# Moving a weight dequantisation from the attention stage to the expert stage, in a kernel of two decoder layers

## The chip, the cores and the metric

One core of a Trainium2 chip runs the whole program. The metric is device microseconds of one execution. TensorE does the matrix products, VectorE, ScalarE and GpSimd work on rows in SBUF, and SyncE (SP) issues most transfers. The kernel before takes 2781.62 us, the median of three runs (2780.09 to 2782.74).

## What is computed

32 sequences of 56 rows of 256 go through two layers. In the first a linear attention over 1500 context rows is followed by a mixture of experts, in the second a softmax attention is followed by a gated feed-forward network whose weights are stored as 4-bit codes.

```python
x = x + tanh(g_xattn[0]) * linear_attention(layernorm(x), ctx)
x = x + tanh(g_ffn[0]) * experts(layernorm(x))            # shared expert + 2 of 8 experts a row
x = x + tanh(g_xattn[1]) * softmax_attention(layernorm(x), ctx)
x = x + tanh(g_ffn[1]) * feed_forward(layernorm(x))       # weights from codes

LUT = [0, .5, 1, 1.5, 2, 3, 4, 6, 0, -.5, -1, -1.5, -2, -3, -4, -6]
def dequant_nvfp4(W_packed, scales, block=32):            # two codes a byte, low one first
    vals = LUT[stack([W_packed & 15, W_packed >> 4 & 15], -1).reshape(N, -1)]
    return (vals.reshape(N, K // block, block) * scales[:, :, None]).reshape(N, K)
```

Only this dequantisation moves. Its result, the weights split into a rounded part and a remainder, goes to two arrays W_hi and W_lo in device memory, which feed_forward loads.

## The kernel before

The program runs its stages one after the other, each as a block in which every engine has an instruction stream of its own and the engines meet by semaphores: a set-up, linear_attention, experts (about 745 to 1094 us of the profile), queries (to 1131), softmax_attention (to 2480) and feed_forward (to the end at 2777).

**Where the dequantisation stands.** softmax_attention runs 32 batches, one sequence each. Four orders written out by hand (TENSOR_ORDER, SCALAR_ORDER, VECTOR_ORDER, GPSIMD_ORDER) say in which order each engine takes its pieces of a batch, one letter a piece. Five of the letters are the dequantisation of one slice of 192 code columns a batch, so that 32 batches make all the weights:
- SP stores the last slice's two parts, 192 KB each, and loads the next slice's codes and scales (load_codes and keep_weights, L1392 to L1401).
- B, VectorE: codes (L1641) takes the low and the high four bits, two integer operations of 192 columns.
- A and N, ScalarE: sign (L1558), one activation, and bend (L1564), two Relus, of 384 columns. The value of a code is a sum of bent lines of its size.
- U and W, GpSimd: halve (L1485), three operations, and value (L1495), six: sums, the product of sign and scale, the value, its rounding to the TensorE type (hi) and the remainder (lo). pass_wait (L1440) puts a one-column operation ahead of some of them.

There is one set of buffers: a slice's parts are overwritten once their stores have landed (w_kept).

**The expert stage** (experts, L669). After the output projection, the layer norm, the router and a ranking of the rows, GpSimd scatters the rows of x with their weights by expert into sorted_x (L792). A list of N = 51 items then runs on all engines: 16 tiles of 112 rows through the shared expert, and between the twelfth and the thirteenth 35 blocks of 128 sorted rows, each through its own expert (items FIRST = 12 to 46). For a block
- SP loads its rows into one of six buffers xb (L754), once the scatter of the block six before has landed, since that scatter reads row numbers in the buffer;
- TensorE turns x (L1048), multiplies for g and u (L1060), turns h of the item before (L1070) and multiplies down (L1078);
- VectorE takes x from its bank (x_turned, L949), makes h = silu(g) * u (product, L957) and the weighted rows y (result, L969), in one of three buffers;
- ScalarE does the SiLU (L811) and the copy of the turned h (L818);
- GpSimd scatters y to its rows in sorted_y (L797):

```python
for b in range(NB):
    pool.wait_ge(y_done, FIRST + b + 1)
    pool.indirect_dma_start(sorted_y[:, :], ...xb[:, b % XB, D + 1:D + 2]..., y[:, b % YB, :], None)
```

After the last block's scatter has landed SP gathers the routed rows (eight transfers into the weights' place) and VectorE adds them to x (add_routed, L977), while the last four tiles pass. The engines' loops over the items stand at L823 (ScalarE), L981 (VectorE) and L1089 (TensorE); each takes the pieces of items i - 2 to i + 1 in a fixed order. The tile xn holds the normed rows of x; nothing reads it once they have been scattered.

## Time and profile before

| | us | |
|---|---|---|
| median of three runs | 2781.62 | 2780.09 to 2782.74 |
| the profiled execution's own time | 2778.7 | |
| its span | 2776.7 | mean granted clock 0.979 |
| TensorE busy | 2626.6 | 95% of the span |
| TensorE's weight loads | 2227.6 | 80% |
| VectorE busy | 1831.1 | 66% |
| GpSimd busy | 1520.6 | 55% |
| ScalarE busy | 1487.1 | 54% |

All durations come from one profiled execution. Busy times are of arithmetic, so that an engine that issues a transfer or waits isn't busy. The ends of TensorE's products are modelled. "L1400" is line 1400 of the kernel; "w_out_hi<-w_turn" says which tile an instruction writes and from which it reads; a bracket at the end of a row of the order of time gives how long the engine had been idle and what released it; SPq and POOLq rows are transfers.

### The profile page before, as it was taken

The numbers are of one execution on the slowest core, as the hardware profiler recorded it, in microseconds if no ns is written. First come the engines' busy times: TensorE is split into PE (matmuls) and PEld (weight loads), VectorE is DVE, ScalarE is ACT, GpSimd is POOL, SyncE is SP. The second block draws the span as 40 slices with busy tenths as digits, with TensorE's granted clock in tenths as the row PEclk, the third lists the DMA queues.
The fourth block names the chain that finished last, engine by engine and source line by source line (L and its number), as shares of the span: only waits on it lengthen the run. The fifth ranks groups of instructions, "written<-read, shape, count | busy, mean of one in ns | idle before, by whom it ended". The sixth has DMA issues, their size and how long they took to land. (4 is left out here: it accounts for less than half of the span.)

```text
span 2776.7 us, 63095 instructions
## 1 busy us (share of the span) xinstructions
PE 2626.6 (95%) x23470; PEld 2227.6 (80%) x23470; DVE 1831.1 (66%) x3075; ACT 1487.1 (54%) x2543; POOL 1520.6 (55%) x1547
## 2 busy tenths in 40 slices
PE   5999999999898997699999999999999999979998
PEld 3999999999765664488888888888888888868998
DVE  4888888888742225466666766666666666655654
ACT  2666666666321221366666666666666666643443
POOL 2988888888532111356556556656656656632322
PEclk9999999999989998799999999999999999999999
DMA  4554454454381112121121122121121112122000
GB/s 122 165 155 145 143 154 143 146 151 143 77 244 52 46 44 67 51 66 52 45 65 63 34 65 63 34 65 63 34 65 63 35 63 64 42 90 99 8 8 14
DMA packets 110936, 225.25 MB, mean 81 GB/s; under 512 B 32800, under 2 KB 81040, under 8 KB 106864
## 3 DMA queue, kind: packets, MB, share of 16 engines
q1 hardware_dynamic: 105536, 215.86, 25.9%
q0 software_dynamic: 3216, 8.29, 0.9%
q8 instruction: 47, 0.77, 0.1%
q10 hardware_dynamic: 2112, 0.12, 0.1%
q14 instruction: 25, 0.20, 0.0%
HBM read 193.24 MB, written 27.33 MB: 79 GB/s over the span
## 5 line engine op out<-in xcount | busy, mean ns | idle before, releaser
L1614 DVE TENSOR_SCALAR_CACHE_REDUCE a_prob<-a_s 112x1500 f32<-112x1500 f32 x256 | 440.3, 1720 | 116.5 <-PE a_s L1723 116.0
L1735 PEld LDWEIGHTS a_p<-ident,a_prob 112*125 112x125 f32 x3072 | 380.2, 188 | 111.8 <-issue 103.2
L1556 ACT COPY a_probT<-a_p 125x448 f32<-125x448 f32 x512 | 248.5, 533 | 375.0 <-PE a_p L1735 375.0
L1735 PE MATMUL a_p<-ident,a_prob 112*125 112x112 f32 x3072 | 445.2, 281 | 2.2 <-ACT a_prob L1549 1.4
L1549 ACT ACTIVATE a_prob<-a_prob,a_mxs 112x1500 f32<-112x1500 f32 x256 | 396.6, 1549 | 65.1 <-DVE a_prob L1614 65.1
L443 POOL TENSOR_TENSOR l_rows_lo<-l_raw,l_rows_hi 125x512 fp32r<-125x512 f32 x192 | 273.5, 1425 | 104.3 <-ACT l_rows_hi L478 104.3
L446 POOL TENSOR_TENSOR l_phik_lo<-l_phif,l_phik_hi 125x512 fp32r<-125x512 f32 x192 | 297.3, 1548 | 11.8 <-ACT l_phik_hi L484 11.8
L542 DVE TENSOR_TENSOR l_ctxT_lo<-l_rawT,l_ctxT_hi 128x500 fp32r<-128x500 f32 x192 | 215.0, 1120 | 94.1 <-ACT l_ctxT_hi L461 94.1
L80 PE MATMUL l_k<-T_Wk_lo,l_ctxT_hi 128*125 128x256 f32 x768 | 224.5, 292 | 36.5 <-DVE l_phif L559 26.7
L80 PE MATMUL a_a<-T_wv_lo,a_ctxT_hi 128*125 128x256 f32 x768 | 231.6, 302 | 0.0
L1453 POOL TENSOR_TENSOR a_ctxT_lo<-a_rawT,a_ctxT_hi 128x1000 fp32r<-128x1000 f32 x96 | 224.1, 2334 | 7.7
L80 PE MATMUL l_g<-l_rows_lo,l_phik_hi 125*128 125x258 f32 x768 | 217.3, 283 | 0.8 <-POOL l_phik_lo L446 0.8
L80 PE MATMUL l_g<-l_rows_hi,l_phik_hi 125*128 125x258 f32 x768 | 217.1, 283 | 0.0
L80 PE MATMUL l_g<-l_rows_hi,l_phik_lo 125*128 125x258 f32 x768 | 216.8, 282 | 0.0
L80 PE MATMUL l_k<-T_Wk_hi,l_ctxT_hi 128*125 128x256 f32 x768 | 216.8, 282 | 0.0
L80 PE MATMUL l_k<-T_Wk_hi,l_ctxT_lo 128*125 128x256 f32 x768 | 216.4, 282 | 0.0
L80 PE MATMUL a_a<-T_wv_hi,a_ctxT_lo 128*125 128x256 f32 x768 | 215.6, 281 | 0.0
L80 PE MATMUL a_a<-T_wv_hi,a_ctxT_hi 128*125 128x256 f32 x768 | 215.3, 280 | 0.0
L491 ACT ACTIVATE l_expk<-l_k 125x512 f32<-125x512 f32 x192 | 115.0, 599 | 173.9 <-PE l_k L80 173.9
L1608 DVE COPY a_val<-a_a 125x512 f32<-125x512 f32 x192 | 132.9, 692 | 112.8 <-PE a_a L80 109.6
L1601 DVE SCALAR_TENSOR_TENSOR a_keyT_lo<-a_a,bk,a_keyT_hi 128x500 fp32r<-128x500 f32 x192 | 141.4, 736 | 70.3 <-ACT a_keyT_hi L1544 70.3
L1621 DVE COPY a_probT<-a_p 125x448 f32<-125x448 f32 x256 | 158.2, 618 | 38.5 <-PE a_p L1735 38.5
(313 smaller groups left out, 6943.7 us busy)
## 6 DMA issues: line engine op xcount, KB each, us to landing
l_rawT<-in_ctxT SPq DMA_DIRECT2D x32, 1500.0 KB, 6.2
a_rawT<-in_ctxT SPq DMA_DIRECT2D x32, 1500.0 KB, 6.8
l_raw<-in_ctx SPq DMA_DIRECT2D x32, 1344.0 KB
e_wall<-in_L_ffn_w_gate_up SPq DMA_DIRECT2D x8, 1024.0 KB
W_hi<-w_out_hi SPq DMA_DIRECT2D x32, 192.0 KB, 6.6
W_lo<-w_out_lo SPq DMA_DIRECT2D x32, 192.0 KB, 6.4
l_raw<-in_ctx SPq DMA_DIRECT2D x32, 156.0 KB
e_xb<-sorted_x SPq DMA_DIRECT2D x35, 129.0 KB, 2.1
```

Source lines behind the costliest of these rows:

```text
L80: mm = pe.matmul(out, lhs, rhs, start=(start and n == 0 and m == 0), stop=(stop and n == len(pairs) - 1 and m == 2))
L443: pool.tensor_tensor(rows.lo[:, sl, 0:D], raw[u][:, sl, :], rows.hi[:, sl, 0:D].bitcast(F32), ALU.subtract).then_inc(rows_lo, 1)
L446: pool.tensor_tensor(flat(phik.lo[:, sl, :]), phif[:, g % 2, :], flat(phik.hi[:, sl, :]).bitcast(F32), ALU.subtract).then_inc(phi_lo, 1)
L542: dve.tensor_tensor(ctxT.lo[:, :, cols], rawT[u][:, :, cols], ctxT.hi[:, :, cols].bitcast(F32), ALU.subtract).then_inc(t_lo, 1)
L1453: pool.tensor_tensor(ctxT.lo[:, :, cols], rawT[:, :, cols], ctxT.hi[:, :, cols].bitcast(F32), ALU.subtract).then_inc(c_lo[g], 1)
L1549: act.activation(prob[j % 2][:, :], prob[j % 2][:, :], ACT.Exp, bias=mxs[:, j:j + 1], scale=-1.0, accum_out=lsum[:, j:j + 1]).then_inc(exp ...
L1556: act.copy(p_target(j, f), p_source(i)).then_inc(p_read[i], 1)
L1601: dve.scalar_tensor_tensor(out=keys(w).lo, in0=a_bank[i][:, 0:GW], scalar=key_bias(w), in1=keys(w).hi.bitcast(F32), op0=ALU.add, op1=ALU.s ...
L1608: dve.tensor_copy(val[:, g * CP:(g + 1) * CP, :, :], a_bank[i][0:CH, :].rearrange("p (c q e) -> p c q e", c=CP, q=PAIRS)).then_inc(a_read[ ...
L1614: dve.tensor_scalar(prob[j % 2][:, :].rearrange("p (g n) -> p g n", g=KG), s_bank[0:TT, :, 0:GW], 1.0, None, ALU.mult, ALU.min, accum_out= ...
L1621: dve.tensor_copy(p_target(j, f), p_source(i)).then_inc(p_read[i], 1)
L1735: mm = pe.transpose(p_bank[i][0:CH, q * TT:(q + 1) * TT], prob[j % 2][:, ch * CH:(ch + 1) * CH], K["ident"][0:TT, 0:TT])
```

## The change

The dequantisation leaves softmax_attention, with its buffers, its semaphores and its five letters, and runs in experts, again as 32 slices of 192 code columns. SP's loop of batches in the attention loses its special first and last batch.

In experts a slice belongs to every item from 14 on but each seventh (SLICES), the last one to item 50. Its buffers lie over xn, after the rows have been scattered; the four 384-column tiles that are written out come in two sets, taken in turn. The three bias constants are set at the stage's start. Per slice
- ScalarE, after the item's SiLU, waits for the four code parts, issues the load of the next codes, waits for the stores of the slice two before, and does four activations (bend); after the copy of the turned h of the item it issues the stores of the slice before (keep_weights) once GpSimd has made it, and the load of the next scales; at its end it waits for all stores;
- VectorE does four integer operations (codes) for the next item's slice at the end of an item, and one product of two inputs, sign times scale (factor), after the item's h;
- GpSimd adds, adds, multiplies, rounds and subtracts (dequantise). Its loop now runs over items, with the scatter of the block three items back ahead of the item's slice.

```diff
+        w_at = lambda n, m: xn_all[:, :, :].rearrange("p t d -> p (t d)")[:, n * WJ:(n + m) * WJ]
+        w_pair = lambda n: w_at(n, 2).rearrange("p (h n) -> p h n", h=2)
+        w_codes, w_scale = c.sb("w_codes", [P, WJ], I32), w_at(0, 1)
+        w_size, w_sign = w_pair(1).bitcast(I32), w_pair(3).bitcast(I32)
+        w_mag, w_four, w_six, w_factor = ([w_pair(5 + 8 * u + 2 * n) for u in range(2)] for n in range(4))
+        w_out = [Parts(w_four[u].bitcast(F32R), w_mag[u].bitcast(F32R)) for u in range(2)]
+        w_bias = {v: c.sb(f"w_bias{n}", [P, 1]) for n, v in enumerate((-4.0, -12.0, 0.5))}
...
+        SLICES = [i for i in range(W_FIRST, N) if (i - W_FIRST) % 7 < 6]
...
-            for b in range(NB):
-                pool.wait_ge(y_done, FIRST + b + 1)
-                pool.indirect_dma_start(sorted_y[:, :], bass.IndirectOffsetOnAxis(ap=xb[:, b % XB, D + 1:D + 2].bitcast(I32), axis=0),
-                                        y[:, b % YB, :], None).then_inc(y_out[b % YB], 16)
+            def dequantise(s):
+                u = s % 2
+                mag, hi = w_mag[u], w_out[u].hi
+                pool.wait_ge(w_bent, 4 * s + 3)
+                pool.tensor_tensor(mag[:, :, :], mag[:, :, :], w_four[u][:, :, :], ALU.add).then_inc(w_sum, 1)
+                pool.wait_ge(w_sum, 3 * s + 1)
+                pool.wait_ge(w_bent, 4 * s + 4)
+                pool.tensor_tensor(mag[:, :, :], mag[:, :, :], w_six[u][:, :, :], ALU.add).then_inc(w_sum, 1)
+                pool.wait_ge(w_sum, 3 * s + 2)
+                pool.wait_ge(w_scaled, s + 1)
+                pool.tensor_tensor(mag[:, :, :], mag[:, :, :], w_factor[u][:, :, :], ALU.mult).then_inc(w_sum, 1)
+                pool.wait_ge(w_sum, 3 * s + 3)
+                pool.tensor_copy(hi[:, :, :], mag[:, :, :]).then_inc(w_made, 1)
+                pool.wait_ge(w_made, 2 * s + 1)
+                pool.tensor_tensor(w_out[u].lo[:, :, :], mag[:, :, :], hi[:, :, :].bitcast(F32), ALU.subtract).then_inc(w_made, 1)
+            for i in range(FIRST, N + 2):
+                b = i - FIRST - 3
+                if 0 <= b < NB:
+                    pool.wait_ge(y_done, FIRST + b + 1)
+                    pool.indirect_dma_start(sorted_y[:, :], bass.IndirectOffsetOnAxis(ap=xb[:, b % XB, D + 1:D + 2].bitcast(I32), axis=0),
+                                            y[:, b % YB, :], None).then_inc(y_out[b % YB], 16)
+                if i in SLICES:
+                    dequantise(slice_of(i))
...
+            def load_codes(s):
+                act.dma_start(w_codes[:, :], a["codes"][:, slice_at(s)]).then_inc(w_in, 16)
+            def load_scales(s):
+                if s:
+                    act.wait_ge(w_scaled, s)
+                act.dma_start(w_scale[:, :], a["code_scales"][:, slice_at(s)]).then_inc(w_scaled_in, 16)
+            def bend(s):
+                u = s % 2
+                act.wait_ge(w_bits, 4 * (s + 1))
+                if s + 1 < B:
+                    load_codes(s + 1)
+                if s >= 2:
+                    act.wait_ge(w_kept[u], 32 * (s // 2))
+                act.activation(w_factor[u][:, :, :], w_sign[:, :, :], ACT.Identity, scale=-0.125, bias=w_bias[0.5][:, :]).then_inc(w_bent, 1)
+                act.copy(w_mag[u][:, :, :], w_size[:, :, :]).then_inc(w_bent, 1)
+                act.activation(w_four[u][:, :, :], w_size[:, :, :], ACT.Relu, bias=w_bias[-4.0][:, :]).then_inc(w_bent, 1)
+                act.activation(w_six[u][:, :, :], w_size[:, :, :], ACT.Relu, scale=2.0, bias=w_bias[-12.0][:, :]).then_inc(w_bent, 1)
+            def keep_weights(s):
+                act.wait_ge(w_made, 2 * (s + 1))
+                act.dma_start(K["W_hi"][:, :, slice_at(s)], w_out[s % 2].hi[:, :, :].bitcast(F32)).then_inc(w_kept[s % 2], 16)
+                act.dma_start(K["W_lo"][:, :, slice_at(s)], w_out[s % 2].lo[:, :, :].bitcast(F32)).then_inc(w_kept[s % 2], 16)
...
+                if i == FIRST:
+                    for r in range(2):
+                        act.wait_ge(scattered[r], 16 * NT)
+                    load_codes(0)
+                    load_scales(0)
+                if i in SLICES:
+                    bend(slice_of(i))
                 if i >= 1:
                     turned(i - 1)
+                if i - 1 in SLICES:
+                    keep_weights(slice_of(i - 1))
+                if i in SLICES and slice_of(i) + 1 < B:
+                    load_scales(slice_of(i) + 1)
+            for u in range(2):
+                act.wait_ge(w_kept[u], 16 * B)
...
+            def codes(s):
+                dve.wait_ge(w_in, 16 * (s + 1))
+                if s:
+                    dve.wait_ge(w_bent, 4 * s)
+                dve.tensor_scalar(w_size[:, 0, :], w_codes[:, :], 7, None, ALU.bitwise_and).then_inc(w_bits, 1)
+                dve.tensor_scalar(w_size[:, 1, :], w_codes[:, :], 4, 7, ALU.logical_shift_right, ALU.bitwise_and).then_inc(w_bits, 1)
+                dve.tensor_scalar(w_sign[:, 0, :], w_codes[:, :], 8, None, ALU.bitwise_and).then_inc(w_bits, 1)
+                dve.tensor_scalar(w_sign[:, 1, :], w_codes[:, :], 4, 8, ALU.logical_shift_right, ALU.bitwise_and).then_inc(w_bits, 1)
+            def factor(s):
+                dve.wait_ge(w_scaled_in, 16 * (s + 1))
+                dve.wait_ge(w_bent, 4 * s + 1)
+                now = w_factor[s % 2]
+                dve.tensor_tensor(now[:, :, :], now[:, :, :], w_scale[:, :].unsqueeze(1).to_broadcast([P, 2, WJ]), ALU.mult).then_inc(w_scaled, 1)
...
                     x_turned(i + 1)
                 if i < N:
                     product(i)
+                if i in SLICES:
+                    factor(slice_of(i))
                 if i >= 2:
                     result(i - 2)
+                if i + 1 in SLICES:
+                    codes(slice_of(i + 1))
...
-    "K11 A P00 P01 E1 "
...
-            def load_codes(b):
-                sp.dma_start(w_codes[:, :], a["codes"][:, bass.ds(b * WJ, WJ)]).then_inc(w_in, 16)
-                sp.dma_start(w_scale[:, :], a["code_scales"][:, bass.ds(b * WJ, WJ)]).then_inc(w_in, 16)
-            def keep_weights(b):
-                sp.wait_ge(w_made, 2 * (b + 1))
-                sp.dma_start(K["W_hi"][:, :, bass.ds(b * WJ, WJ)], w_out.hi[:, :, :].bitcast(F32)).then_inc(w_kept, 16)
-                sp.dma_start(K["W_lo"][:, :, bass.ds(b * WJ, WJ)], w_out.lo[:, :, :].bitcast(F32)).then_inc(w_kept, 16)
...
-                if not first:
-                    keep_weights(b - 1)
-                    load_codes(b)
...
-            def halve(b):
-                pool.wait_ge(w_bits, 2 * (b + 1))
-                pool.wait_ge(w_signed, b + 1)
-                pass_wait()
-                pool.tensor_scalar(w_half[:, :, :], w_nib[:, :, :], 0.5, 0.0, ALU.mult, ALU.add).then_inc(w_part, 1)
-                pool.tensor_scalar(w_turn[:, :, :], w_sign[:, :, :], 2.0, -2.0, ALU.mult, ALU.add).then_inc(w_part, 1)
-                pool.wait_ge(w_part, 2 * (b + 1))
-                pool.tensor_tensor(w_half[:, :, :], w_half[:, :, :], w_turn[:, :, :], ALU.add).then_inc(w_halved, 1)
-            def value(b):
-                pool.wait_ge(w_bent, 2 * (b + 1))
-                pool.tensor_tensor(w_four[:, :, :], w_four[:, :, :], w_half[:, :, :], ALU.add).then_inc(w_step, 1)
-                pool.wait_ge(w_in, 32 * (b + 1))
-                pool.tensor_tensor(w_sign[:, :, :], w_sign[:, :, :], w_scale[:, :].unsqueeze(1).to_broadcast([P, 2, WJ]),
-                                   ALU.mult).then_inc(w_step, 1)
-                pool.wait_ge(w_step, 3 * b + 2)
-                pool.tensor_tensor(w_four[:, :, :], w_four[:, :, :], w_six[:, :, :], ALU.add).then_inc(w_step, 1)
-                pool.wait_ge(w_step, 3 * b + 3)
-                wait(pool, w_kept, 32 * b)
-                pool.tensor_tensor(w_turn[:, :, :], w_four[:, :, :], w_sign[:, :, :], ALU.mult).then_inc(w_valued, 1)
-                pool.wait_ge(w_valued, b + 1)
-                pass_wait()
-                pool.tensor_copy(w_out.hi[:, :, :], w_turn[:, :, :]).then_inc(w_made, 1)
-                pool.wait_ge(w_made, 2 * b + 1)
-                pool.tensor_tensor(w_out.lo[:, :, :], w_turn[:, :, :], w_out.hi[:, :, :].bitcast(F32), ALU.subtract).then_inc(w_made, 1)
...
-            def sign(b):
-                act.wait_ge(w_bits, 2 * (b + 1))
-                wait(act, w_made, 2 * b)
-                act.activation(w_sign[:, :, :], w_nib[:, :, :], ACT.Sign, scale=-1.0, bias=w_bias[7.5][:, :]).then_inc(w_signed, 1)
-            def bend(b):
-                act.wait_ge(w_halved, b + 1)
-                wait(act, w_made, 2 * b)
-                act.activation(w_four[:, :, :], w_half[:, :, :], ACT.Relu, bias=w_bias[-2.0][:, :]).then_inc(w_bent, 1)
-                act.activation(w_six[:, :, :], w_half[:, :, :], ACT.Relu, scale=2.0, bias=w_bias[-6.0][:, :]).then_inc(w_bent, 1)
...
-            def codes(b):
-                dve.wait_ge(w_in, 32 * (b + 1))
-                wait(dve, w_halved, b)
-                dve.tensor_scalar(w_nib[:, 0, :], w_codes[:, :], 15, None, ALU.bitwise_and).then_inc(w_bits, 1)
-                dve.tensor_scalar(w_nib[:, 1, :], w_codes[:, :], 4, 15, ALU.logical_shift_right, ALU.bitwise_and).then_inc(w_bits, 1)
...
```

## Rows read from the trace of the kernel before

**Rows 1.** Busy us (instructions) by stretch: PE, PEld, DVE, ACT, POOL; clock, DMA.

```profile
1774.00:1815.20 41.20, 41.20 (x484) 34.47 (x476) 28.48 (x46) 26.13 (x43) 24.27 (x30) 1.00 0.18 54
902.60:914.24 11.64, 11.64 (x45) 7.22 (x44) 3.01 (x6) 2.37 (x4) 1.92 (x2) 1.00 0.15 45
```

**Rows 2.** PE's waits from 1157 to 2480: us in total, times, longest.

```profile
PE a_p L1735 <- ACT a_prob L1549: 1.4, 2, 0.7
```

**Rows 3.** Order of time, attention's start: start, us, instruction, [idle before <-releaser].

```profile
1141.08 0.19 POOL L1442 TENSOR_TENSOR a_free<-a_one 128x1 f32<-128x1 f32 x1 [7.53 <-DMA a_rawT<-in_ctxT]
```

**Rows 4.** Order of time: two blocks of the expert stage.

```profile
902.60 0.38 PE L1048 MATMUL e_d<-ident,e_xb 128*128 128x128 f32 x2
...
903.56 0.96 POOL L797 DMA_INDIRECT sorted_y<-e_y,e_xb  x1 [4.86 <-DVE e_y L969]
...
904.74 0.60 ACT L811 ACTIVATE e_sil<-e_g 128x512 f32<-128x512 f32 x1 [3.08 <-PE e_g L1060]
...
906.51 0.69 DVE L957 TENSOR_TENSOR e_h<-e_sil,e_u 128x512 f32<-128x512 f32 x1 [2.89 <-issue]
...
912.08 0.60 PE L1070 MATMUL e_d<-ident,e_h 128*128 128x128 f32 x4
...
914.24 0.38 PE L1048 MATMUL e_d<-ident,e_xb 128*128 128x128 f32 x2
```

**Rows 5.** Transfers: a weight slice's write; blocks in, rows out.

```profile
L1400 SPq DMA_DIRECT2D W_hi<-w_out_hi x32: 560/637/662, 1190.5 to 2455.8; - x32
...
DMA to landing us min/median/max: 2.3/6.6/6.8
...
e_xb<-sorted_x SPq DMA_DIRECT2D x35, 129.0 KB, 2.1
...
sorted_y<-e_y,e_xb POOLq DMA_INDIRECT x35, 2.4
```

**Rows 6.** Tile w_nib: count, ns least, median, most.

```profile
L1645 DVE TENSOR_SCALAR w_nib<-w_codes x32: 227/229/255, 1159.5 to 2436.8; 128x192 int32<-128x192 int32 x32
L1646 DVE TENSOR_SCALAR w_nib<-w_codes x32: 251/254/255, 1159.6 to 2436.9; 128x192 int32<-128x192 int32 x32
```

**Rows 7.** Lines of the first stage, where VectorE and GpSimd meet.

```profile
L542 DVE TENSOR_TENSOR l_ctxT_lo<-l_rawT,l_ctxT_hi x192: 665/1022/1775, 62.6 to 722.4; 128x500 fp32r<-128x500 f32 x192
...
L548 DVE TENSOR_SCALAR l_expk<-l_expk x192: 361/908/1537, 66.9 to 727.7; 125x512 f32<-125x512 f32 x192
...
L446 POOL TENSOR_TENSOR l_phik_lo<-l_phif,l_phik_hi x192: 1271/1722/1770, 70.6 to 731.8; 125x512 fp32r<-125x512 f32 x192
...
L443 POOL TENSOR_TENSOR l_rows_lo<-l_raw,l_rows_hi x192: 1267/1457/1726, 69.3 to 730.5; 125x512 fp32r<-125x512 f32 x192
```

**Rows 8.** ScalarE: two activations in time; SiLU's table loads.

```profile
2448.63 0.60 ACT L1568 ACTIVATE w_four<-w_half,w_bias 128x384 f32<-128x384 f32 x1
2449.14 0.60 ACT L1569 ACTIVATE w_six<-w_half,w_bias 128x384 f32<-128x384 f32 x1
...
L811 ACT ACT_TABLE_LOAD  x1: 1283/1283/1283, 781.1 to 781.1; - x1
```

**Rows 9.** Order of time: GpSimd in one dequantisation.

```profile
2451.86 1.01 POOL L1503 TENSOR_TENSOR w_four<-w_four,w_six 128x384 f32<-128x384 f32 x1
2452.96 1.02 POOL L1506 TENSOR_TENSOR w_turn<-w_four,w_sign 128x384 f32<-128x384 f32 x1
...
2454.77 1.01 POOL L1511 TENSOR_TENSOR w_out_lo<-w_turn,w_out_hi 128x384 fp32r<-128x384 f32 x1
```

**Rows 10.** Order of time: a scatter that followed another.

```profile
837.50 0.94 POOL L792 DMA_INDIRECT sorted_x<-e_xn,e_posi  x1 [0.30 <-issue]
```

**Rows 11.** Order of time: end of the expert stage.

```profile
1066.08 0.96 POOL L797 DMA_INDIRECT sorted_y<-e_y,e_xb  x1 [4.64 <-DVE e_y L969]
1071.64 0.96 POOL L797 DMA_INDIRECT sorted_y<-e_y,e_xb  x1 [4.60 <-DVE e_y L969]
...
1080.51 2.48 DVE L977 TENSOR_TENSOR x<-x,e_wall 112x1024 f32<-112x1024 f32 x2 [3.60 <-DMA e_wall<-sorted_y]
```

52 lines of the change are left out of this document (18 added, 34 removed).

## Prediction

> **What bounds the kernel now.** I read first the busy time by stretch, then TensorE's waits, then the order of time inside one expert block. In the attention stage, where the dequantisation stands now, TensorE is busy 41.20 of the 41.20 us of a batch, at full granted clock, while VectorE has 28.5, ScalarE 26.1 and GpSimd 24.3 [rows 1]. From the first batch to the end of that stage TensorE's list of waits has five entries, the largest 1.4 us in all [rows 2]. The dequantisation lies on three engines that have a third of their time free. So it costs nothing where it is, and taking it out can give nothing back but a part of those few us. The start of the stage offers nothing either: GpSimd waits 7.53 us there for the first context [rows 3], and the three small bias settings and two loads that leave that place lie beside this wait.
>
> The expert stage is bound by TensorE too. A block takes 5.82 us ((914.24 - 902.60)/2) [rows 4]: x turned, g, u, h turned, down, and again; TensorE is busy all 11.64 us of two such blocks, VectorE 3.01 (three operations a block), ScalarE 2.37 (SiLU 0.60 and a copy of 0.59), GpSimd 1.92 (one scatter a block) [rows 1, 4]. What can delay TensorE has slack. The product h is ready at 907.20 and is turned at 912.08: 4.9 us [rows 4]. The scatter of block b starts at 903.56 and frees the buffer for block b+6, whose x is turned at 914.24: 10.68 us [rows 4]. Of these, 2.4 go into the scatter's landing and 2.1 into the load's [rows 5]. So a scatter may start 6.2 us later than today before TensorE waits for it. This is the number on which everything turns, because the change puts a slice ahead of each such scatter on GpSimd.
>
> **What leaves.** Two VectorE, three ScalarE and nine GpSimd instructions of a batch with two short fillers, four transfers on SP. Cover: TensorE, as above. Gain taken: 0; bounds: 0 to about 4 us, the five entries of [rows 2] all gone.
>
> **What comes, per slice; 32 slices, six in every seven iterations of 5.82 us (40.74 us a group).**
>
> *VectorE*: four int32 operations of 0.23 to 0.25, 0.96 in all [rows 6], and one two-input product of 384 columns. A two-input operation of 500 columns takes 0.665 alone [rows 7], by columns 0.51; I take 0.55. With its own 1.5 that is 3.0 of 5.82. Behind the waiting codes stand the eviction of x and the next product; x is wanted an iteration later, so both are hidden.
>
> *ScalarE*: four activations at a spacing of 0.51, the last 0.60: 2.13 [rows 8]. Four transfers are issued on its queue; today's issue of such a write takes 0.64 [rows 5], so about 2.5. With its own 1.19 this is 5.8 if issue and arithmetic don't overlap, 3.3 if they do. It fits either way, but just. Where its queue waits for GpSimd's two parts, the loads of scales and the next SiLU stand behind; they have the 4.9 us of slack. Identity and Relu now run between SiLUs. The trace shows one table load for 51 SiLUs with 51 copies among them [rows 8] and no Relu beside a SiLU, so the price lies between 0 and two loads of 1.28 a slice, which ScalarE could not hide. I take 0, as the rows of the copy are nearest. The Trainium skill (ScalarE: Activation LUTs, Table sets: the hidden batching unit) says that relu, copy and identity are filler in every set; by that the sum stays, and no run shows it yet.
>
> *GpSimd*, the one that decides: add, add, multiply, round, subtract. From today's rows, start to start, the second add to the end of the last subtract takes 3.92 and a wait-bound operation 1.10 [rows 9]. In the 3.92 stands a filler like that of [rows 3], 0.19 long; the next operation starts before its end, so that I count 0.13: 3.92 - 0.13 + 1.10 = 4.89. The scatter costs 0.94 + 0.30 = 1.24 [rows 10]. So 6.13 an iteration against 5.82: it falls back 0.31 each time and catches up in the seventh, since 6 x 6.13 + 1.24 = 38.0 of 40.74.
>
> *The port.* The new VectorE operations read and write SBUF while GpSimd does. In the first stage the same two engines do that: GpSimd's L446 takes 1.27 at best and 1.72 in the median, beside a VectorE operation that takes 0.665 alone; L443 1.27 and 1.46, beside one of 0.361 [rows 7]. So GpSimd pays the other's length less about 0.2 (0.45 and 0.19). For a slice: 0.55 - 0.2 plus 4 x 0.04, together 0.5 us. Bounds: 0, if they happen not to meet, and 1.51, the whole VectorE time. I take 0.5, as these rows are the same engines on the same kind of operands. GpSimd then needs 6.63 an iteration and falls back 0.81.
>
> *The delay of the scatter.* SiLU starts at 904.74; the third activation ends at 904.74 + 0.60 + 1.02 + 0.60 = 906.96. The slice ends at 907.0 + 5.39 = 912.4; the scatter that was due at 903.56 + 5.82 = 909.38 is 3.0 late. Five slices on: 3.0 + 5 x 0.81 = 7.05, that is 0.85 over the slack of 6.2. The slice's two writes of 192 KB start when GpSimd turns to the scatter, on the same transfer engines; they land in 2.3 at best and 6.6 behind a 1500 KB load [rows 5]. For the scatter's and the load's landings beside them I add 0.5 (bounds 0 and 4.3, the difference of those two). TensorE then waits 1.35 us in a group. Loads behind late scatters stand in four groups, as there are 35 blocks: 5.4 us.
>
> *The end of the stage.* The routed rows are gathered when the last scatter has landed, and VectorE's tail starts with the gather [rows 11]. The last scatter but one, due 5.6 before 1071.64, is 7.05 late; the last one follows 1.24 behind, at 1074.3 instead of 1071.64: 2.7 us. The last slice's product, 0.55, stands inside that tail. Its weights are written by then: the tail still has over 9 us to go.
>
> Sum: 5.4 + 2.7 + 0.55 = 8.6 us. The profiled execution took 2778.7 for a span of 2776.7; the median of the runs, 2781.62, is 2.9 above it. I add the sum to the median: 2790.2 us. A measurement here can tell about 0.2%, 5.6 us.
>
> **The rivals.**
>
> *The slack takes it all (same).* If the engines' operations seldom meet, GpSimd's slice is 4.89. The first scatter is 2.5 late, the sixth 2.5 + 5 x 0.31 = 4.1, under 6.2, and the last scatter of all (1066.1 + 4.1 + 1.24 = 1071.4) isn't late. The point from which it holds: the sixth scatter's lateness and the longer landings stay under 6.2 together. Left is 0.55 in the tail: 2782.2 us. For it: GpSimd's operations on 384 columns hardly vary today (1.00 to 1.02 in [rows 9]). Against: VectorE's operations then mostly read PSUM.
>
> *ScalarE's writes set the pace (slower).* A slice may only overwrite its set when the writes of two slices before have landed. If ScalarE issues them only behind its arithmetic, a round is 0.64 issue, the second write's landing, 2.13, and 0.59 for the copy. With 4.45 for the landing (between 2.3 and 6.6) that is 7.8 against 5.82: 12 us late over six slices, 5.8 given back by the seventh iteration, 6.2 x 5 - 4.9 of slack = 26 us: 2808. At 2.3 it is 5.66 and costs nothing; at 6.6 it would be some 90 us. For it: the median. Against: in attention the writes queue behind 1500 KB, which the expert stage doesn't load.
>
> *The port goes to one engine whole (slower).* If GpSimd pays VectorE's full 1.51 a slice, it needs 7.64 an iteration. The first scatter is 4.0 late, the sixth 4.0 + 5 x 1.82 = 13.1; 6.9 of wait in four groups, 8.8 at the end and 0.55: 37 us, 2818.6. For it: VectorE's own operations there stretch from 0.36 to as much as 1.54 [rows 7], as if they stood outside a closed door. Against: the same rows give GpSimd's share as length less 0.2. The Trainium skill (SBUF — State Buffer, SBUF: two separate sides) states this as a rule: whichever of the two starts first holds the shared port pair for its whole instruction and the other blocks. The rows of the first stage agree with it in kind.
>
> *Faster.* A gain over 5.6 us is more than all the waits of [rows 2]. It would need stalls inside TensorE's busy time, whose ends are modelled: 0.2 us of a batch of 41.20 [rows 1] lost to the dequantisation's traffic would be 6.4 us in 32, and with only the slack case's cost 2776. Nothing in the rows speaks for it, but they could not show it.
>
> **How the numbers follow.** Forecast 0.39, with a range of its own of 2785 to 2797 from the bounds 0 and 1 us of landing and 0.4 to 0.75 of port; the slack takes it 0.33; ScalarE's writes 0.11; the port whole 0.10; faster 0.07. Slower by over 0.2% (above 2787.2): 0.33 of the forecast's 0.39, and both slow rivals: 0.54. Within 0.2%: 0.33 + 0.06 = 0.39. Faster: 0.07. The range goes from 2781, where the slack case begins, to 2812, which holds half of the two slow rivals; outside are the gain (0.07) and the upper half of those (0.10), under 0.2.
>
> **What would show it.** In the changed profile: 41.20 a batch in attention, unchanged; blocks of 5.82 in the first iterations of a group and TensorE waiting for a load of x near the end of it; scatters 3 us late behind a group's first slice and about 7 behind its sixth; GpSimd's operations over 1.0 where VectorE's product meets them; one table load in the stage; the gather about 8 us later than today. Wrong in kind would be: batches under 41.2 (attention did pay for the dequantisation), TensorE waiting for h or its turned copy (ScalarE or VectorE set the pace), or no wait at all in the blocks.

## The result and the profile after

The changed kernel takes 2787.32 us (median of 20 runs, 2785.35 to 2790.35), the kernel before 2781.1 in the same series (20 runs, 2776.95 to 2785.37). The ratio is 1.0022 with a 95% interval of 1.0015 to 1.0029: slower by some 6 us (4 to 8), where 2790.2 had been forecast.

I cut the expert stage at four instants that both traces have: the first SiLU, the turn of block 6's x, the turn of block 34's x (28 blocks later) and the end of the last add of routed rows. The first fence gives the busy time by stretch of the kernel before, the second that of the changed one (columns: length, TensorE, its weight loads, VectorE, ScalarE, GpSimd, granted clock, share and GB/s of the transfers), with a stretch of the attention as in [rows 1] behind it.

```profile
783.71:885.14 101.43, 94.45 (x332) 53.71 (x332) 33.95 (x92) 18.88 (x33) 33.15 (x38) 0.95 0.47 165
885.14:1048.10 162.96, 162.96 (x617) 101.04 (x616) 42.10 (x84) 33.12 (x56) 26.85 (x28) 1.00 0.15 45
1048.10:1093.30 45.20, 38.23 (x143) 22.96 (x141) 18.52 (x24) 7.47 (x13) 4.79 (x5) 1.00 0.37 96
```

```profile
785.79:887.27 101.48, 94.45 (x332) 53.63 (x332) 41.06 (x107) 24.43 (x45) 43.46 (x49) 0.95 0.49 168
887.27:1051.96 164.69, 163.92 (x617) 100.99 (x616) 104.99 (x204) 78.24 (x152) 144.61 (x149) 1.00 0.44 132
1051.96:1100.08 48.12, 39.92 (x143) 23.90 (x141) 31.54 (x50) 17.09 (x33) 34.82 (x35) 0.96 0.56 166
...
1774.00:1815.20 41.20, 41.20 (x475) 34.39 (x475) 28.16 (x44) 24.68 (x39) 16.49 (x20) 1.00 0.11 40
```

The first stretch is as it was, the 28 blocks take 1.73 us more, the end of the stage 2.92 more: 4.65 in all. In the blocks GpSimd went from 26.85 to 144.61 us of work, that is 88% of the stretch. In the attention GpSimd fell from 24.27 to 16.49 us in a stretch of 41.20 [rows 1], and TensorE is busy all of it as before: what left has given nothing back.

The profiled execution of the changed kernel has a span of 2785.7, 9.0 over the one before. Of this, 2.1 lie ahead of the first SiLU and are there already in the linear attention, which the change doesn't touch; 2.8 lie in the attention and are no part of the price either, since seven of the runs below take no longer there than the kernel before, with the same attention as the changed kernel (last section).

**The blocks.** First block 5's result y in the kernel before; its scatter is in [rows 4]. Then the order of time of the changed kernel, first group of six slices: the result y of blocks 0 and 5, the scatters of blocks 0, 5 and 6, three turns of x, the middle one of which, block 11's, needs block 5's scatter, and the g behind the first two.

```profile
902.80 0.48 DVE L969 TENSOR_SCALAR e_y<-e_d,e_xb 128x256 f32<-128x256 f32 x1 [1.42 <-PE e_d L1078]
```

```profile
875.84 0.48 DVE L1045 TENSOR_SCALAR e_y<-e_d,e_xb 128x256 f32<-128x256 f32 x1 [0.36 <-PE e_d L1175]
879.39 1.04 POOL L831 DMA_INDIRECT sorted_y<-e_y,e_xb  x1 [0.16 <-issue]
...
904.94 0.48 DVE L1045 TENSOR_SCALAR e_y<-e_d,e_xb 128x256 f32<-128x256 f32 x1 [0.95 <-PE e_d L1175]
...
910.55 0.38 PE L1145 MATMUL e_d<-ident,e_xb 128*128 128x128 f32 x2
...
910.77 1.93 PE L1157 MATMUL e_g<-e_wall,e_xT 128*128 x4
911.01 1.03 POOL L831 DMA_INDIRECT sorted_y<-e_y,e_xb  x1 [0.15 <-issue]
912.35 0.97 POOL L831 DMA_INDIRECT sorted_y<-e_y,e_xb  x1 [0.30 <-issue]
...
916.43 0.38 PE L1145 MATMUL e_d<-ident,e_xb 128*128 128x128 f32 x2
...
916.98 1.98 PE L1157 MATMUL e_g<-e_wall,e_xT 128*128 x4 [0.17 <-issue]
...
922.68 0.38 PE L1145 MATMUL e_d<-ident,e_xb 128*128 128x128 f32 x2
```

y of block 0 is ready at 876.32 and scattered at 879.39, 3.07 later, that of block 5 at 905.42 and 911.01, 5.59 later; before it was 0.28 each time (903.28 to 903.56 [rows 4]). By the prediction's measure they are 2.8 and 5.3 late. From 911.01 it is 5.42 to the turn at 916.43. That turn stands 5.88 behind the one before and the next one 6.25 behind it, where 5.82 are due: 0.06 and 0.43 are lost.

Yet no turn waits for its load here. TensorE's waits from 880 to 1060 us have one entry (what it waited for, us in total, times, longest), and the load of block 11 has landed before its turn:

```profile
PE e_g L1157 <- issue: 0.8, 3, 0.4
```

```profile
L768 SPq DMA_DIRECT2D e_xb<-sorted_x x1: 320/320/320, 913.8 to 913.8; - x1
...
DMA to landing us min/median/max: 2.2/2.2/2.2
```

It starts at 913.84 and lands 2.25 later, 0.34 before the turn at 916.43. What comes late is the g behind the turn: it starts 0.55 after it instead of 0.22 (910.77 behind 910.55), and the bracket names TensorE's own issue. TensorE's instruction stream runs ahead of its products, and it has to pass the wait for the load before it fetches the place of the next weights (L1182) and issues the turn and the g. Here that fetch stands at 916.1, just behind the landing and 0.3 ahead of the turn; for the next turn, whose load came in time, it stands 3.6 ahead. So a late load takes away the lead. Six loads of the 28 blocks land less than 0.77 us ahead of their turn: those of the blocks 10, 11, 23, 25, 31 and 32, by 0.71, 0.34, 0.12, 0.69, 0.73 and 0.29. The turn behind each of these comes 0.06, 0.43, 0.65, 0.09, 0.03 and 0.47 late, so that lead and loss add up to 0.76 to 0.78 each time. They lie in three places, with 0.49 us lost in the first, 0.74 in the second and 0.50 in the third, together 1.73.

**VectorE and GpSimd beside each other.** Lines of the changed kernel (ns least, median, most): GpSimd's second add and product, VectorE's third integer operation and its product of two inputs; and ScalarE's table loads.

```profile
L818 POOL TENSOR_TENSOR e_xn<-e_xn x32: 992/1072/1205, 875.1 to 1085.5; 128x384 f32<-128x384 f32 x32
L821 POOL TENSOR_TENSOR e_xn<-e_xn x32: 994/1062/1117, 876.4 to 1090.1; 128x384 f32<-128x384 f32 x32
...
L1054 DVE TENSOR_SCALAR e_xn<-w_codes x32: 246/1048/1058, 870.8 to 1081.5; 128x192 int32<-128x192 int32 x32
L1062 DVE TENSOR_TENSOR e_xn<-e_xn x32: 549/824/1835, 874.3 to 1089.4; 128x384 f32<-128x384 f32 x32
...
L847 ACT ACT_TABLE_LOAD  x1: 1283/1283/1283, 783.3 to 783.3; - x1
```

GpSimd's add pays 0.07 (0.996 in the median without VectorE's part, run 7), VectorE's third integer operation 0.80: 0.25 becomes 1.05, about the length of the add beside it. The other three have medians of 0.25 to 0.32. And one table load stands in the stage, so Identity, Relu and the copy between SiLUs cost none.

**The end of the stage.** First the kernel before, h of the last tile, its turn and product on TensorE and the last add (its first add is in [rows 11]), then the changed kernel with its last scatter, the gather and the first add as well.

```profile
1083.03 0.69 DVE L957 TENSOR_TENSOR e_h<-e_sil,e_u 112x512 f32<-112x512 f32 x1
...
1083.77 0.60 PE L1070 MATMUL e_d<-ident,e_h 112*128 112x112 f32 x4 [1.83 <-DVE e_h L957]
...
1084.26 1.95 PE L1078 MATMUL e_d<-e_wall,e_hT 128*112 128x256 f32 x8
...
1090.82 2.48 DVE L977 TENSOR_TENSOR x<-x,e_wall 112x1024 f32<-112x1024 f32 x2
```

```profile
1076.60 0.97 POOL L831 DMA_INDIRECT sorted_y<-e_y,e_xb  x1 [0.30 <-issue]
...
1079.56 3.88 SPq L774 DMA_DIRECT2D e_wall<-sorted_y  x8
...
1085.61 3.19 DVE L1070 TENSOR_TENSOR x<-x,e_wall 112x1024 f32<-112x1024 f32 x2 [2.87 <-DMA e_wall<-sorted_y]
...
1088.83 0.69 DVE L1033 TENSOR_TENSOR e_h<-e_sil,e_u 112x512 f32<-112x512 f32 x1
...
1089.57 0.86 PE L1167 MATMUL e_d<-ident,e_h 112*128 112x112 f32 x4 [3.77 <-DVE e_h L1033]
...
1090.53 3.26 PE L1175 MATMUL e_d<-e_wall,e_hT 128*112 128x256 f32 x8
...
1097.59 2.49 DVE L1070 TENSOR_TENSOR x<-x,e_wall 112x1024 f32<-112x1024 f32 x2
```

Counted from the turn of block 34's x, the last scatter starts 24.64 behind instead of 23.54, the gather 27.60 instead of 26.0. The first pair of adds then takes 3.19 instead of 2.48, beside GpSimd's last slice. h of the last tile stands behind that pair on VectorE, so TensorE is idle 3.77 us, not 1.83, and the eight products that follow take 3.26, not 1.95: the granted clock of this stretch is 0.96 instead of 1.00, and 0.50, the half level of 1.2 GHz, from 1089.8 to 1093.2, where those products stand. VectorE waits for them in turn.

### The profile page after: what moved, and what is told of

Its sections match the earlier page's. It is cut to its first block and busy times, and to the rows that moved or that the text cites. A ratio compares the mean times of both kernels' runs of the same rounds, so it can differ in the third digit from the quotient of the medians.

```text
span 2785.7 us, 62598 instructions
## 1 busy us (share of the span) xinstructions
PE 2635.4 (95%) x23470; PEld 2232.7 (80%) x23470; DVE 1902.0 (68%) x3171; ACT 1501.6 (54%) x2575; POOL 1430.6 (51%) x1355
## 5 line engine op out<-in xcount | busy, mean ns | idle before, releaser
L1510 POOL TENSOR_TENSOR a_free<-a_one 128x1 f32<-128x1 f32 x96 | 18.5, 193 | 496.1 <-PE a_a L80 488.7
```

## The experiments

The theory: two places cost the time, late scatters in the blocks and the stage's end, both because GpSimd needs 6.3 us an item for slice and scatter ((911.01 - 879.39) / 5) while TensorE needs 5.82. Rivals were the stores' traffic, ScalarE or VectorE as the new bound, and a change in the attention. Most whole times differ by less here than their intervals are wide, so the stretches decide. In the table "blocks" and "end" are the second and third stretch from above, and "gather" is the time from the turn of block 34's x to the first gather. Lateness in the expectations is counted from y's end (0.28 in the kernel before). Each stretch comes from one profiled execution. The blocks' code is the same in the changed kernel and in the runs 3 and 11, and they lose 1.73, 1.43 and 2.84 us there, so a difference of less than about 1 us in the blocks of a run with late scatters shows nothing. Edits are shown against the changed kernel, in their main lines.

| run | blocks | gather | end | ratio to before (95%) |
|---|---|---|---|---|
| before | 162.96 | 26.00 | 45.21 | |
| changed | 164.69 | 27.60 | 48.12 | 1.0022 (1.0015 to 1.0029) |
| 1 stores only | 162.96 | 26.00 | 44.52 | 1.0007 (0.9998 to 1.0016) |
| 2 nine buffers of x | 162.96 | 27.81 | 48.35 | 1.0019 (1.0009 to 1.0028) |
| 3 no last two slices | 164.39 | 27.83 | 47.74 | 1.0019 (1.0010 to 1.0029) |
| 4 scatter inside the slice | 162.96 | 27.94 | 48.81 | 1.0017 (1.0008 to 1.0026) |
| 5 nine buffers, early slices | 163.87 | 27.93 | 48.36 | 1.0009 (1.0000 to 1.0018) |
| 6 as 5, scatter inside | 164.36 | 28.07 | 47.64 | 1.0016 (1.0007 to 1.0025) |
| 7 no VectorE part | 162.95 | 26.02 | 49.38 | one run, 2783.96 us |
| 8 stores at the end | 163.75 | 27.40 | 48.11 | one run, 2825.73 us |
| 9 first add on VectorE | 162.96 | 26.12 | 49.01 | one run, 2785.09 us |
| 10 as 9, early slices | 162.96 | 26.00 | 44.67 | 0.9996 (0.9987 to 1.0005) |
| 11 last product first | 165.80 | 27.93 | 49.35 | 1.0014 (1.0005 to 1.0024) |
| 12 scatter behind | 220.86 | 35.22 | 56.97 | 1.0267 (1.0250 to 1.0284) |

**1. The stores alone.**

```diff
-                if i in SLICES:
-                    dequantise(slice_of(i))
...
-                act.wait_ge(w_made, 2 * (s + 1))
+                act.wait_ge(w_made, 4)
...
-                if i in SLICES:
-                    bend(slice_of(i))
...
-                if i in SLICES:
-                    factor(slice_of(i))
...
-                if i + 1 in SLICES:
-                    codes(slice_of(i + 1))
```

> Leaves out all arithmetic of the dequantisation and the loads of codes and scales: the 32 pairs of stores alone remain in the expert stage, from sets filled once with a constant (so the feed-forward weights are that constant). Theory (GpSimd's late scatters and VectorE's tail cost the time): the scatters start when y is ready, so from the turn of block 6's x to that of block 34 it takes 162.96 us as before (164.69 in the changed kernel), from there to the end of the last add of routed rows 45.2 as before (48.1 changed). Attention batches stay at 41.25. Time about 1.4 us over before, ratio 1.0005. Rival (the stores' traffic delays the scatters' and loads' landings): over 164 us for the 28 blocks, and a ratio of 1.001 or more. Second rival (attention's own change gains): a ratio under 0.999.

The blocks are those of before, and the end is 0.7 us shorter, which shows how far it varies by itself. So 64 stores of 192 KB on the same transfer engines cost nothing that can be seen without the arithmetic, and nothing is gained or lost in the attention. The second rival falls. The first falls for stores at these times: here a store is issued 2.5 us ahead of a scatter, in the changed kernel mostly within 0.2 us of one, and run 8 comes back to it.

**2. Nine buffers of x.**

```diff
-XB, YB = 6, 3
+XB, YB = 9, 3
```

> The changed kernel with nine buffers for a block's x instead of six, so that a scatter may be three blocks (17.5 us) later before a load waits for it. Theory: the waits inside the blocks go, 162.96 us for the 28 blocks instead of 164.69; the end stays at 48.1, as the last scatter is as late as it was; ratio to before 1.0016. Rival (VectorE's or ScalarE's new work, or the stores' traffic, makes TensorE wait for h, its copy or its own operands): 164.7 us for the 28 blocks, ratio 1.0022.

The 28 blocks are back at 162.96, with scatters as late as in the changed kernel (3.07 to 5.59 behind y in the first group). What cost 1.73 was the wait of the loads for buffers, not VectorE, ScalarE or the stores. The end stays.

**3. No arithmetic in the last two slices.**

```diff
+        MADE = 30
+        makes = lambda i: i in SLICES and slice_of(i) < MADE
...
-                if i in SLICES:
+                if makes(i):
                     dequantise(slice_of(i))
```

> The changed kernel without the arithmetic of the last two of the 32 slices, those of the items 49 and 50 (their stores repeat the two slices before). Theory: VectorE's tail sets the end; its first two adds of routed rows go back from 3.19 to 2.48 us and the product of two inputs between them goes, so the stretch from the turn of block 34's x to the last add's end falls from 48.1 to about 46.2; what is left over 45.2 is the gather's lateness. The 28 blocks stay at 164.7. Ratio to before 1.0015. Rival (the lateness of the gather alone sets the end): 48.1 stays, ratio 1.0022.

A miss: 47.74, not 46.2. The trace of this run, in order of time:

```profile
1086.10 2.48 DVE L1072 TENSOR_TENSOR x<-x,e_wall 112x1024 f32<-112x1024 f32 x2 [5.33 <-DMA e_wall<-sorted_y]
...
1089.36 0.60 PE L1169 MATMUL e_d<-ident,e_h 112*128 112x112 f32 x4 [3.56 <-DVE e_h L1035]
...
1089.84 3.55 PE L1177 MATMUL e_d<-e_wall,e_hT 128*112 128x256 f32 x8
```

The pair takes 2.48 again, as expected. But the gather is 1.8 late, h is late with it, TensorE's pause is 3.56 and its products take 3.55 at the half clock. A late gather is enough by itself to lose 2.5 us.

**4. The scatter inside the slice.**

```diff
-                b = i - FIRST - 3
+                b = i - FIRST - 2
...
+                scatter(b)
                 pool.wait_ge(w_sum, 3 * s + 2)
```

> The changed kernel with the scatter of a block one item earlier, between the second add and the product of the slice on GpSimd, not behind the whole slice. Theory: the scatters start about 2 us earlier (1 late behind a group's first slice, 3.5 behind the sixth), under the slack of 5.4, so the 28 blocks take 162.96 us; the last scatter stands behind no slice and the gather starts on time, so the end falls from 48.1 to about 46.9; ratio to before 1.0012. Rival (it is the sum of GpSimd's work a group, not the place of the scatter): 164.7 and 48.1 stay, ratio 1.0022.

The place of the scatter decides, as the theory has it for the blocks: it starts 0.3 to 2.3 behind y in the first group, and 162.96 returns. The end was missed: counted from the turn of block 34's x, y of that block comes 0.3 later (23.57 instead of 23.27), its scatter still stands behind a slice that runs until 24.97, and the gather is late by 1.9.

**5 and 6. Early slices.**

```diff
-        FIRST, W_FIRST = 12, 14
+        FIRST, W_FIRST = 12, 13
...
-        SLICES = [i for i in range(W_FIRST, N) if (i - W_FIRST) % 7 < 6]
+        SLICES = [i for i in range(W_FIRST, N) if (i - W_FIRST) % 12 < 11][:32]
```

> The changed kernel with nine buffers for a block's x, and the 32 slices one item earlier and closer together (items 13 to 46, eleven in every twelve), so that no slice stands in the last four items. Theory (late scatters and what the last two slices do to the tail are the whole loss): within a run of eleven slices the scatters fall back to about 8 us late, but nine buffers take that, so the 28 blocks take 162.96 us; the last scatter and the gather are on time (26.0 us behind the turn of block 34's x), the adds of routed rows take 2.48 a pair, TensorE keeps its full clock in the tail, and the end takes 45.2 as before the change. Ratio to before 1.000. Rival (something else of the new work costs the rest): the end stays over 47 or the ratio over 1.0015.

> As the run with nine buffers and early slices, and the scatter one item earlier between a slice's second add and its product. Theory: scatters at most 3 late, blocks 162.96, end 45.2, ratio 1.000: nothing is left that it could gain over the run without it, as those waits are gone already. Rival (late scatters also cost where no load waits for them): 1 us or more better than that run.

Both missed. With nine buffers no load waits, but in the run without the scatter inside the lateness stops growing at 7.5 behind y, since y itself then comes some 6.3 apart, at GpSimd's pace. ScalarE's waits in run 5 (waiter, what it waited for, us in total, times, longest) and one of them in order of time:

```profile
ACT e_xn L873 <- DMA W_lo<-e_xn: 18.7, 18, 1.6
```

```profile
1050.24 0.61 ACT L873 ACTIVATE e_xn<-e_xn,w_bias 128x384 f32<-128x384 int32 x1 [1.01 <-DMA W_lo<-e_xn]
```

That is the wait that the prediction priced as a rival: a slice may not overwrite its set before the stores of two slices back have landed. In the changed kernel the same wait comes to 0.9 us in all, in run 6 to 10.4 in 23 times. By these waits, with eleven slices in a row GpSimd never catches up, its late parts make late stores, those hold ScalarE, and ScalarE's next SiLU and copy are late. Block 34's y comes 2 us later and the gather with it. No run removed this wait alone, so this chain is read and not tested.

**7. Without VectorE's part.**

```diff
-                if i in SLICES:
+                if i in SLICES[:2]:
                     factor(slice_of(i))
...
-                if i + 1 in SLICES:
+                if i + 1 in SLICES[:2]:
                     codes(slice_of(i + 1))
```

> The changed kernel without VectorE's part of the dequantisation from the third slice on (four integer operations and the product of two inputs; the loads of codes and scales go with them; the weights are wrong by that). Theory (VectorE's operations hold GpSimd up a little): GpSimd's operations take 1.00, 0.50 and 1.00 throughout, it falls back 0.31 an item, the sixth scatter of a group is some 4.4 late instead of 5.6, the 28 blocks take 162.96 instead of 164.69. Rival (GpSimd's pace is its own): 5.6 late and 164.7 stay.

As expected in the blocks: GpSimd's second add has a median of 0.996 instead of 1.072, the sixth scatter of the first group starts 4.30 behind y, not 5.59, and no time is lost. The end got worse although the gather was on time. In its order of time the first pair of adds and GpSimd's last slice stand side by side:

```profile
1082.11 3.70 DVE L1070 TENSOR_TENSOR x<-x,e_wall 112x1024 f32<-112x1024 f32 x2 [3.64 <-DMA e_wall<-sorted_y]
1082.87 1.85 POOL L818 TENSOR_TENSOR e_xn<-e_xn 128x384 f32<-128x384 f32 x1
```

3.70 instead of 2.48 for VectorE's pair, 1.85 instead of 1.00 for GpSimd's add: when both want it, both pay. So the last slices are enough by themselves as well.

**8. The stores at the end of the stage.**

```diff
-                if i - 1 in SLICES:
-                    keep_weights(slice_of(i - 1))
...
+            for s in range(B):
+                keep_weights(s)
```

> The changed kernel with all 64 stores moved from the items to the end of the expert stage, from the two sets as they then are (the weights are wrong by that, and the stage's end is some 40 us longer, which says nothing). Theory (the stores lengthen the landings of the scatters and loads): the scatters stay up to 5.6 late, but the 5.4 us between a late scatter and the turn of the x that waits for it shrink to about 4.7, so that TensorE hardly waits: 163.2 us or less for the 28 blocks. Rival (the landings don't depend on the stores): 164.7 stays, with 5.4 between scatter and turn.

Between the two: 163.75, with two of the three places left. Block 5's scatter and the turn that needs it are still 5.36 apart, but the expectation was wrong to go by that: the turn doesn't wait, so this distance is only the 10.68 us of before less the scatter's lateness. The landings themselves are a little shorter (scatter to landing, median by the list of transfers, 2.8 us with the stores and 2.6 without; 2.4 in [rows 5], and 2.4 in run 1, with all the stores). So the stores make at most half of the 0.4 by which the scatters land later. What hangs on it here, 0.94 of 1.73 us, is less than the blocks differ between executions of the same code, so that the stores' share stays open.

**9 and 10. The first addition on VectorE, and the slices early.**

```diff
-                pool.tensor_tensor(mag[:, :, :], mag[:, :, :], w_four[u][:, :, :], ALU.add).then_inc(w_sum, 1)
...
+                dve.wait_ge(w_bent, 4 * s + 3)
+                dve.tensor_tensor(w_mag[s % 2][:, :, :], w_mag[s % 2][:, :, :], w_four[s % 2][:, :, :], ALU.add).then_inc(w_scaled, 1)
```

and in run 10, with six buffers as in the changed kernel, also

```diff
-        FIRST, W_FIRST = 12, 14
+        FIRST, W_FIRST = 12, 13
...
-        SLICES = [i for i in range(W_FIRST, N) if (i - W_FIRST) % 7 < 6]
+        SLICES = [i for i in range(W_FIRST, N)][:32]
```

> The changed kernel with the first of a slice's two additions on VectorE, behind the product of two inputs, instead of on GpSimd. Theory (GpSimd's slice and scatter of 6.3 us an item against 5.82 is what makes the scatters fall back): with 5.2 us GpSimd keeps up, the scatters stay some 2.5 late through a group instead of up to 5.6, the 28 blocks take 162.96 us, the last scatter is on time; the two slices in the tail still meet VectorE's adds there, so the end stays at 47 or more. Rival (the lateness only goes to VectorE): TensorE waits for h or the result, over 163.5 for the 28 blocks.

> The same addition on VectorE, and the 32 slices in the items 13 to 44 without a pause. Theory: GpSimd keeps up without the seventh item, so neither blocks nor tail lose anything: 162.96 and 45.2 us, the gather 26.0 behind the turn of block 34's x, ratio to before 1.000. Rival (something else in the new work costs time): a ratio over 1.001 with one of the three stretches longer.

These settle it. In run 9 every scatter behind a slice starts 3.0 to 3.2 behind y, the last one on time, the blocks are back and the end is not, with two slices still in it. In run 10 no slice is left there. Its stretch of 28 blocks, GpSimd's first operation of one slice, and the last scatter, gather and last add:

```profile
887.68:1050.64 162.96, 162.96 (x618) 100.89 (x616) 111.20 (x252) 84.15 (x168) 130.56 (x141) 1.00 0.50 147
```

```profile
968.96 0.99 POOL L816 TENSOR_TENSOR e_xn<-e_xn 128x384 f32<-128x384 f32 x1 [0.77 <-DVE e_xn L1061]
...
1074.18 0.96 POOL L828 DMA_INDIRECT sorted_y<-e_y,e_xb  x1 [4.60 <-DVE e_y L1042]
...
1076.64 4.36 SPq L774 DMA_DIRECT2D e_wall<-sorted_y  x8
...
1092.83 2.48 DVE L1069 TENSOR_TENSOR x<-x,e_wall 112x1024 f32<-112x1024 f32 x2
```

VectorE does more here than in the changed kernel (111.20 against 104.99), and it costs nothing. GpSimd idles 0.77 us an item, so slice and scatter take 5.05 of the 5.82. The whole loss is gone: 2780.73 us, level with the kernel before within the interval and, by the two ratios, about 0.26% better than the changed kernel. It doesn't beat the kernel before, since the attention has nothing to give back.

**11. The last product ahead of the first add.**

```diff
-                if i < N:
+                if i < N - 1:
                     product(i)
...
+                if i == N - 2:
+                    product(N - 1)
                 if i >= N - 2:
                     add_routed(i - N + 2)
```

> The changed kernel with the product h of the last tile ahead of the first add of routed rows on VectorE, where that engine waits for the gather anyway. Theory (in the tail the late gather makes h late, TensorE then stands idle for 3.8 us and does the next product at half the clock, for which VectorE waits): TensorE's pause and its half clock go, the end falls from 48.1 to about 46.6; the 28 blocks stay at 164.7; ratio to before 1.0017. Rival (VectorE's own stretched adds and the gather's landing set the end): 48.1 stays within 0.5.

A miss that corrects the theory. h is early now, but the products need the bank that VectorE empties behind the adds:

```profile
1092.39 3.73 PE L1177 MATMUL e_d<-e_wall,e_hT 128*112 128x256 f32 x8 [3.75 <-DVE x L1039]
...
1096.85 3.72 PE L1177 MATMUL e_d<-e_wall,e_hT 128*112 128x256 f32 x8 [0.74 <-DVE x L1039]
```

TensorE's pause has only moved, and now both groups of products take 3.7 at half the clock. The order on VectorE is not the lever; a gather on time with GpSimd quiet is (run 10). The blocks' extra 1.1 comes from the third group, where the scatter of block 19 took 4.8 us to land instead of 2.8; why it did is open.

**12. The scatter behind the slice.**

```diff
+                if i in SLICES:
+                    dequantise(slice_of(i))
                 if 0 <= b < NB:
...
-                if i in SLICES:
-                    dequantise(slice_of(i))
```

> The changed kernel with the scatter of a block behind the slice of its item, not ahead of it. Theory (a scatter may be some 5.3 us late before TensorE waits for the load behind it, whatever GpSimd does in that time): a slice of 5.1 more stands ahead of each scatter, so they are about 8.4 late behind a group's first slice and 11 behind its sixth; what is over 5.3 to 6 is waited for, some 5 us in each of four groups, so the 28 blocks take about 183 us (178 to 187) instead of 164.7; the end is 50 to 53, as the last scatter stands behind the slice of item 49; ratio to before 1.009 to 1.011. Rival (GpSimd's work of a group counts, and not where the scatter stands): 164.7, ratio 1.002.

The side is right and the size is short by a factor of three: 57.9 us in the blocks, not 20; the end was missed too, 57.0 instead of 50 to 53. TensorE's wait for the loads of x, and one round in order of time:

```profile
PE e_d L1145 <- DMA e_xb<-sorted_x: 32.9, 17, 3.9
```

```profile
922.58 0.60 ACT L847 ACTIVATE e_sil<-e_g 128x512 f32<-128x512 f32 x1 [5.20 <-PE e_g L1157]
...
924.68 1.00 POOL L815 TENSOR_TENSOR e_xn<-e_xn 128x384 f32<-128x384 f32 x1 [7.68 <-ACT e_xn L875]
...
930.02 1.03 POOL L833 DMA_INDIRECT sorted_y<-e_y,e_xb  x1 [0.16 <-issue]
...
935.50 0.69 PE L1145 MATMUL e_d<-ident,e_xb 128*128 128x128 f32 x2 [3.25 <-DMA e_xb<-sorted_x]
...
936.34 3.78 PE L1157 MATMUL e_g<-e_wall,e_xT 128*128 x4 [0.15 <-issue]
```

It is a ring: the slice waits for its item's SiLU (GpSimd idle 7.68), the scatter for the slice, the load for the scatter, TensorE for the load (3.25), and the next SiLU but one for TensorE. From 922.58 to 935.50 it is 12.9 us; the turn stands two items behind that SiLU, in front of that item's g, so two items can't pass in less than that and the g (2 x 5.82 = 11.6 before). And after this wait the four products of g take 3.78, at the half clock, instead of 1.88, and the turn 0.69 instead of 0.38. I had counted a wait once a group; in a ring it comes again and again, at 17 of the 28 turns, 32.9 us together. That the scatter stands ahead of its slice is worth 63 us (2848.8 against 2785.7 by span).

## Why the prediction was right

**Right: what leaves gives nothing.** TensorE is busy through a whole stretch of 41.20 us in both kernels, and run 10 without any loss elsewhere ends level with before (0.9987 to 1.0005).

**Right: GpSimd's pace and the scatter's lateness decide.** The first late scatter came 2.8 late (forecast 3.0). Removing an add from GpSimd (9, 10), the late loads (2) or the scatter's place (4) each removed the blocks' loss, and putting the slice in front of the scatter made it some thirty times as large (12).

**Mis-sized: "GpSimd pays the other's length less about 0.2", 0.5 us a slice.** It pays 0.3 an item: 6.32 us with VectorE's operations beside it, 6.01 without them (run 7, second group of slices; the sum had 6.13, with 1.24 for a scatter that takes 1.06 from its start to the next operation's). So it falls back 0.50 an item instead of 0.81, and the sixth scatter is 5.3 late, not 7.05. The rows of the first stage had shown GpSimd's side only in the median, and they came from operations over larger tiles. Here most meetings are paid by VectorE, where they are hidden. The Trainium skill (SBUF — State Buffer, SBUF: two separate sides) calls the shared port pair an exclusive lock: GpSimd's operation, or one of VectorE's in a two-port mode or with two inputs in SBUF, holds it for its whole instruction when it starts first. VectorE's 1.05 instead of 0.25 agrees with that, and so does GpSimd's 0.07 if it mostly starts first; no run tests who does.

**Mis-sized the other way: the slack of 6.2, or 5.7 with the 0.5 for longer landings.** A load has to land 0.77 us ahead of its turn, a term that the sum didn't have, and the scatters land 0.4 later: 10.68 - 2.8 - 2.1 - 0.77 leaves 5.0. Lateness came out 1.75 smaller and the slack 0.7 smaller, so that 0.3 is over by these medians and 0.5 was lost in the first and in the last place, where I had 1.35. TensorE "waiting for a load of x", as the prediction had it, was not seen in these blocks: the loss is in the issue of g. By the letter that is a sign of being wrong that the prediction named, "no wait at all in the blocks"; in kind it was right, since the late load is what costs (run 2). One group, the second, stays under the slack, and the third loses 0.65 of its 0.74 behind a scatter that was only 4.3 late but took 3.7 to land. Three places, 1.73 us, stand against four groups, 5.4. This term, 3.7 too large, is why the sum was high.

**Right sum, wrong make: the end.** Forecast 2.7 + 0.55 = 3.25, measured 2.92. The gather is 1.6 late within the stretch, not 2.7; the rest is VectorE's first adds beside GpSimd (3.19 for 2.48) and TensorE's pause with the half clock behind it, neither of which I had named. Run 3 (late gather alone, 2.5 us) and the runs 7 and 9 (slices alone, 4.2 and 3.8) show that each cause is enough: they don't add up. All three are well over the 0.7 by which the end varies by itself (run 1).

**Partly luck: the total.** The stretches show 4.65 us where the sum had 8.6. The medians lie 6.2 apart, inside their interval of 4 to 8, and no stretch accounts for the 1.6 between. That the forecast, 2790.2, stands within 3 us of 2787.32 says less for the sum than it seems to.

**Right: the table loads.** One in the stage (1.283 us), so 0 was the right end of that range. The Trainium skill (ScalarE: Activation LUTs, Table sets: the hidden batching unit) had relu, copy and identity in every set; this trace agrees.

**The rivals.** "The slack takes it all" needed lateness under 4.1 and a quiet end; run 7 shows the first part (4.3 behind y, no loss). "ScalarE's writes set the pace" isn't at work in the changed kernel (0.9 us of such waits) but was a wait of 18.7 us in run 5. "The port whole" on GpSimd's side is out.

## What to carry to other kernels

Work that costs nothing on idle engines beside a bound one should not be moved into a stage where it shares an engine with a step that the bound engine waits for, unless slice and step together fit the stage's period with room: 6.3 us an item against 5.82 cost 0.2%, 5.05 cost nothing (run 10). When a step is put in an in-order queue, look for what it frees: a buffer freed late by a few us is harmless up to a slack that can be read from the trace, with the landings and the lead of the waiting engine's instruction stream taken off, and costs the excess above it; it becomes a ring if the late step waits in turn for that engine (run 12). And leave the tail of a stage free of moved work: there it met the gather and the engine that closes the stage.

## What was not expected of the hardware

A pause of TensorE was paid twice here: behind one of 2.4 to 3.8 us the next eight products of 256 columns took 3.26 to 3.73 us instead of 1.89 to 1.95, at half the clock, in the changed kernel and in the runs 3, 7, 9 and 11. With a pause of 1.83 (before) or 1.69 (run 10) the clock stayed.

A load that comes just in time is already late: one that landed 0.34 us ahead of its turn cost 0.43, as TensorE then has nothing issued ahead. Lead and loss add up to 0.76 to 0.78 at the six turns of the changed kernel, and at the nine in the runs 3, 8 and 11.

An attention batch takes 41.20 us in one execution and 41.25 in another, through all 30 batches of the steady state, and the code does not decide it. In the profiled execution of the changed kernel the first transposition of two batches stands 41.24 apart,

```profile
1295.08 0.36 PE L1744 MATMUL a_p<-ident,a_prob 112*125 112x112 f32 x1
...
1336.32 0.36 PE L1744 MATMUL a_p<-ident,a_prob 112*125 112x112 f32 x1
```

in run 11 too, and 41.20 in runs 1 to 10 and 12 with the same attention. Besides, the first two batches stand 41.7 to 41.8 apart in the changed kernel and the runs 2, 4, 8 and 10, and 40.1 to 40.2 in the others and before. The two are 1.4 and 1.7 us of a span; why is open.
